# Value loads issued in lots of four, two and two within the chunk that uses them

## What was changed

The loads of a chunk's values were issued in two lots of four: the first at the end of the chunk before, the second right behind the chunk's first exponential. Now all eight are issued in the chunk itself: four behind its first exponential, two behind the second staging copy, two at the end, behind the second exponential, the third copy and the write of the staged values. The first staging copy moves ahead of the first exponential. In chunk 0 the first exponential moves ahead of the second lot of loads.

```diff
--- before.py
+++ after.py
@@ -521,26 +521,26 @@
             load_values(0, range(0, 4))
             stage_heads(3)
             write_values(3)
+            exps(0, 0)
             load_values(0, range(4, REGIONS))
-            exps(0, 0)
             stage_heads(AHEAD)
             exps(0, 1)
             write_values(AHEAD)
             act.wait_ge(vb_zero[1], 1)
-            load_values(1, range(0, 4))
             for k in range(1, NC):
                 later = k + AHEAD
-                exps(k, 0)
-                load_values(k, range(4, REGIONS))
                 if later < NC:
                     stage_head(later, 0)
+                exps(k, 0)
+                load_values(k, range(0, 4))
+                if later < NC:
                     stage_head(later, 1)
+                load_values(k, range(4, 6))
                 exps(k, 1)
                 if later < NC:
                     stage_head(later, 2)
                     write_values(later)
-                if k + 1 < NC:
-                    load_values(k + 1, range(0, 4))
+                load_values(k, range(6, REGIONS))
 
             def copy_slots(u):
                 act.wait_ge(xg_tr, u + 1)
```

## The computation

```python
xn = layernorm(x)                                  # (4, 1024, 128)
Q, K, V = [(xn @ W.T).reshape(b, s, 16, 8) for W in (Wq, Wk, Wv)]
scores = einsum('bshd,bstd->bsht', Q, K) / sqrt(8)  # heads against heads, token by token
attn = softmax(scores, axis=-1)
a = einsum('bsht,bstd->bshd', attn, V).reshape(b, s, 128) @ Wfc.T
gate = softmax(xn @ Wg + bg)
top_scores, top = top_k(gate, 2)
experts = einsum('bteh,ehc->btec', relu(einsum('btc,ech->bteh', xn, W1) + b1), W2) + b2
f = sum(experts[top] * softmax(top_scores))
out = x + a + f
```

## Where the time went without the edit

| what | us |
|---|---|
| time, median of 3 runs (lowest to highest) | 313.78 (312.04 to 314.29) |
| the profiled execution: its own time | 314.31 |
| the profiled execution: its span | 312.6 |
| TensorE matmuls busy | 253.1 (81%) |
| VectorE busy | 170.5 (55%) |
| GpSimd busy | 154.3 (49%) |
| ScalarE busy | 81.4 (26%) |
| ScalarE's issue of value loads (L484) on the chain that ended last | 4.3% of the span |

### Profiler output for the unedited kernel

One profiled execution on the slowest core, in us unless ns is written; L12 is line 12 of the kernel. 1 busy time (PEld: TensorE's weight loads), 2 busy tenths in 40 slices (PEclk: granted clock), 3 DMA queues, 4 the chain that ended last, 5 costly groups with the idle time before them and its releaser, 6 DMA issues.

```text
span 312.6 us, 8198 instructions
## 1 busy us (share of the span) xinstructions
PE 253.1 (81%) x3225; PEld 212.4 (68%) x3225; DVE 170.5 (55%) x434; ACT 81.4 (26%) x179; POOL 154.3 (49%) x171
## 2 busy tenths in 40 slices
PE   0399768995989986967989999999999999998000
PEld 0259334654478776856879989999999999997000
DVE  7993874452335687762364445454544454544094
ACT  4533523221222001100323243242333333341000
POOL 4837527777777777200035446463464635545300
PEclk9999998998699999997899999999999999999655
DMA  5995688969798878586967677786877879761398
GB/s 179 412 374 102 137 172 186 225 161 205 180 218 222 192 198 220 163 276 161 93 172 258 222 247 251 257 254 215 274 239 247 264 231 289 224 200 44 127 380 323
DMA packets 90197, 68.76 MB, mean 220 GB/s; under 512 B 65216, under 2 KB 74944, under 8 KB 90160
## 3 DMA queue, kind: packets, MB, share of 16 engines
q1 hardware_dynamic: 75648, 54.88, 62.6%
q0 software_dynamic: 4320, 9.15, 8.3%
q10 hardware_dynamic: 10192, 4.21, 5.6%
HBM read 43.61 MB, written 24.61 MB: 218 GB/s over the span
## 4 chain that ended last, share of the span: by engine, by line
PE 59%; DMA 13%; DVE 9%; SPq 6%; ACTq 5%; issue 4%; ACT 2%; POOL 1%; POOLq 0%; DVEq 0%
PE ps L989 19%; PE ps L998 19%; PE ps L875 5%; PE ps L860 5%; PE ps L893 4%; ACTq L484 4%; DMA vb<-ybuf 3%; DMA o_heads<-on 3%; DMA stage<-slots 3%; PE ps L849 2%; PE ps L979 2%; DMA qkv<-stage 2%; SPq L286 2%; DMA vb<-qkv 1%; ACT stage L461 1%
## 5 line engine op out<-in xcount | busy, mean ns | idle before, releaser
L441 POOL DMA_INDIRECT ybuf<-ex,dst_of x71 | 68.0, 957 | 96.4 <-DVE ex L815 82.3
L417 POOL DMA_INDIRECT slots<-xrow,slot x64 | 61.6, 963 | 24.7 <-issue 19.2
L989 PE MATMUL ps<-dif,wb 128*128 128x256 f32 (+1 forms) x320 | 70.6, 364 | 1.8 <-DVE xrow L787 1.2
L998 PE MATMUL ps<-wb,xrow 128*128 128x128 f32 x568 | 69.8, 275 | 0.0
L998 PEld LDWEIGHTS ps<-wb,xrow 128*128 128x128 f32 x568 | 66.6, 192 | 0.7
L989 PEld LDWEIGHTS ps<-dif,wb 128*128 128x128 f32 x320 | 54.5, 194 | 8.4 <-issue 2.1
L556 ACT ACTIVATE xrow<-ps,wb 128x256 f32<-128x256 f32 (+1 forms) x80 | 31.7, 447 | 83.6 <-PE ps L989 83.6
L787 DVE TENSOR_SCALAR xrow<-ps,wb 128x256 f32<-128x256 f32 (+1 forms) x80 | 32.6, 450 | 32.1 <-PE ps L989 32.1
L893 PE MATMUL ps<-vb,etz 128*32 128x72 f32 x1024 | 34.2, 302 | 5.4 <-DVE etz L739 2.8
L893 PEld LDWEIGHTS ps<-vb,etz 128*32 128x32 f32 x1024 | 31.8, 127 | 9.7 <-DVE etz L739 6.9
L875 PE MATMUL ps<-qk 64*32 64x128 f32 x1024 | 32.7, 394 | 4.5 <-ACT stage L464 3.1
(11 more groups left out here) (124 smaller groups left out, 196.4 us busy)
## 6 DMA issues: line engine op xcount, KB each, us to landing
wb<-in_wpack SPq DMA_DIRECT2D x40, 578.0 KB, 4.2
slots<-xg SPq DMA_DIRECT2D x1, 4795.0 KB, 20.6
qkv<-stage SPq DMA_DIRECT2D x17, 256.0 KB
qk<-qkv SPq DMA_DIRECT2D x64, 64.0 KB
vb<-ybuf SPq DMA_DIRECT2D x8, 512.0 KB, 6.8
xg<-slots SPq DMA_DIRECT2D x31, 128.0 KB, 4.2
xt<-in_x SPq DMA_DIRECT2D x4, 512.0 KB, 6.8
vb<-qkv ACTq DMA_DIRECT2D x64, 32.0 KB
```

Of the source, the lines that this page charges most:

```text
L417: pool.indirect_dma_start(out=slots, out_offset=bass.IndirectOffsetOnAxis(ap=slot[:, k, t:t + 1], axis=0), in_=xrow[:, t, :], in_offset=No ...
L441: pool.indirect_dma_start(out=ybuf, out_offset=bass.IndirectOffsetOnAxis(ap=dst_of[:, at + n:at + n + 1], axis=0), in_=ys[:, u % RING, n, ...
L989: mm(p_h[j][:, 0:n], wb[:, r, w1_at + j * P:w1_at + (j + 1) * P], xgT[:, r, 0:n], start=True, stop=True).then_inc(h_mm, 1)
L998: last = mm(p_y[u % 2][:, n * DM:(n + 1) * DM], hT[:, r, j, n * P:(n + 1) * P], wb[:, r, w2_at + j * DM:w2_at + (j + 1) * DM], start=(j == ...
```

## Expected

The prediction took the ring of attention chunks, tight in the last ones, as the bound, with late values delaying the weighing: 11.4 + 4 - 2.7 - 5.8, about 7 us slower, so 321 us, range 313.5 to 328 us.

## On the chip

The edit cost 4.3% of the run time.

The changed kernel takes 326.55 us (median of 4 runs, 324.69 to 327.93) against 313.96 us for the kernel before, measured with it (4 runs, 312.04 to 314.29). The ratio is 1.0432, with a 95% interval of 1.0384 to 1.0479: 12.6 us slower. Medians here take in every execution; ratios and intervals leave out those over 1.5% above the fastest of their kernel.

What follows compares the result with a forecast made beforehand.

Steps and rivals of the forecast that it cites:

- to the first expert tile: TensorE's idle time of 1.76 us before the first expert tile, forecast to be given back.
- Chunks 1 to 3: Weighing in chunks 1 to 3: other TensorE work hides part of the delay, leaving 4 us of loss.
- The early copy: Chunks 1 to 3: first copy ahead of the loads saves TensorE's 0.88 us wait, 0.9 us a chunk, 2.7 us.
- Chunk 4's delay: Chunk 4: VectorE's work on the expert tables should hide the later weighing, so no loss was counted.
- Chunks 5, 6 and 7: Last chunks: weighing starts 5.2 us after the exponential's start, not 1.44 us; 3.8 us more each, together 11.4 us.
- the ring: Attention chunks: exponential, transpose, weighing, next second scores, their maximum and difference, next exponential; 9.1 us from chunk 6 to 7.
- The gain at the first chunk: First chunk: starts without eight loads ahead of it, giving back about 2 us.
- The expert tiles: Expert tiles: some 2 us given back because expert rows already lie ready.
- The way in which the change could have won: Loads land within 2.5 us, ScalarE's queue runs 2 to 3 us a chunk faster: 310 us; faster by over 1%: 0.12.

## Review

### Why the prediction was right in its direction and where its terms were off

The main cause: two of each chunk's eight value loads are issued behind the second exponential, too late for the weighing of the values, which follows that exponential within 1.4 to 2.1 us in the last chunks of the kernel before. TensorE's idle time ahead of the weighing grew from 5.4 to 26.3 us. With those two loads moved back ahead of the exponential and everything else left as changed, the kernel took 315.4 us instead of 326.55; with those two loads moved behind it as the only change, it took 323.5 us instead of 314.0.

That the values would become the last thing the weighing waits for, and that a slowdown follows, was forecast and is what the runs show. The forecast time, 321 us, was 5.55 us too low. By place, in the two profiled executions (us; measured is how much later the changed kernel gets through that part than the one before):

| where | forecast | measured |
|---|---|---|
| up to the weighing of chunk 0 | -2 | 2.45 |
| chunks 1 to 3, less the gain by the early copy | 1.3 | 6.65 |
| chunk 4, to the first exponential of chunk 5 | 0 | -2.29 |
| from there to the weighing of chunk 7 | 11.4 | 8.37 |
| to the first expert tile | -1.76 | -1.97 |
| expert tiles | -2 | -0.81 |
| sum | 6.9 | 12.4 |

- **Chunks 1 to 3** are the step that failed most: 4 us of loss, a count with no row behind it, less 2.7 us for the earlier copy. The weighing came 5.5 to 8.0 us behind the exponential, not 2.2 to 3.7 us. In chunk 3 a third copy and a write stand between the exponential and the last two loads, whose issue starts 1.63 us behind the start of the exponential; it lasts 2.80 us, and the weighing starts 3.54 us later. TensorE's other work hid less than was thought. With the two loads of chunks 4 to 7 moved back ahead of the exponential already, moving those of chunks 1 to 3 as well was worth 6.65 us in the time too (322.05 to 315.4 us); that it is the same figure is chance.
- **The early copy** was to save 0.88 us in each of three chunks. That figure is the wait for the copy in chunk 3 alone; in chunks 1 and 2 of the kernel before it was 0.63 and 3.47 us:

```profile
62.37 1.12 PE L860 MATMUL ps<-xnT,wqkv 128*128 128x512 f32 x2 [0.63 <-ACT stage L461]
...
77.02 2.08 PE L860 MATMUL ps<-xnT,wqkv 128*128 128x512 f32 x2 [3.47 <-ACT stage L461]
```

After the change one wait of 0.88 us is left of the three, but TensorE then stands ahead of the weighing instead, and the gain wasn't paid: with the first copy put back behind the first exponential and its four loads, the time was 324.0 us, no longer than with it early. Only with the late loads moved ahead of the second exponential does a gain in these chunks show: chunk 4 is then weighed at 103.59 us instead of 107.95 us. How much of that is the copy's, and how much comes from the other lots, no run separates.
- **Chunk 4's delay** was to be hidden behind VectorE's work on the expert tables. It was, and 2.3 us of the earlier delay with it: against the kernel before, the weighing of chunk 3 came 9.10 us later, that of chunk 4 11.12 us and the first exponential of chunk 5 only 6.81 us (115.58 to 122.39 us). With the two loads moved back ahead of the second exponential in chunks 4 to 7 alone, chunk 4 was weighed 4.88 us earlier, but that exponential came only 2.28 us earlier, about the 2.16 us by which chunk 3 was early already.
- **Chunks 5, 6 and 7** were forecast to lose 3.8 us each, 11.4 us together. The weighing's distance from the exponential grew by 2.93, 2.29 and 3.18 us, 8.4 us together. The sum added the whole exponential, 0.63 us, ahead of the issue, but the issue starts 0.06 to 0.07 us behind the start of the exponential, in the kernel before as well (129.22 and 129.29 us): that is 1.7 us of the 3.0 us. Another 0.8 us is the distance before, taken as chunk 6's 1.44 us for all three (1.63, 1.44 and 2.09 us). The issue of two loads, put at 1.3 us, took 1.04, 2.08 and 0.78 us, 1.3 us in the mean; from its end to the weighing it was 3.46, 1.59 and 4.42 us, 3.2 us in the mean, against 3.3 us forecast. That these means came out so close is partly luck, as the single values are far apart. The values weren't wholly outside the ring before, either: in chunk 5 the weighing already waited for a load last, by 0.26 us (transpose until 121.24, weighing from 121.50 us).
- **The gain at the first chunk** didn't come. In the run with all of a chunk's loads ahead of its second exponential, whose clock at the start was that of the kernel before, chunk 0 was weighed at 57.59 us against 57.44 us. The rows of the kernel before have the reason: the loads were issued until 48.39 us, and the first exponential then still waited for VectorE. Four of the eight loads stand ahead of it in the changed kernel, too.

```profile
45.92 2.47 ACTq L484 DMA_DIRECT2D vb<-qkv  x4
49.29 0.63 ACT L490 ACTIVATE ex<-dif 128x512 f32<-128x512 f32 x1 [3.82 <-DVE dif L732]
```

- **The expert tiles.** The idle time before the first of them was used up (1.76 us to none), as forecast. The 2 us from expert rows lying ready didn't come: from the first transposed rows to the third expert tile it took 10.67 us before and 10.33 us after, and up to the end of the span 0.81 us were gained.

The way in which the change could have won, by loads landing within 2.5 us and an early gain that outweighs the late loss, had both parts against it: of chunks 5 to 7 only chunk 6's last load came that fast (1.59 us), and the early chunks lost time.

So the loss in the last chunks was forecast 3.0 us too large and that in the early chunks 5.35 us too small, chunk 4 hid 2.3 us more than was counted, and some 3 us of gains didn't come. With the 2.45 us by which the profiled execution was late at chunk 0, where TensorE had run at the lower clock for a while (28 to 36 us) ahead of anything that the change moves, these add up to the difference. Terms that were off both ways cancelled in part, so the forecast is nearer to the measured time than its terms are.

The lesson is in the Trainium skill, "DMA: Bandwidth & Descriptors", section "Rules for kernel authors": issue the DMA early, compute, and wait on its semaphore late, so that its fixed setup cost overlaps. The runs agree: moving the same two loads ahead of the exponential that precedes their use gave back 11.2 us.

### What to carry to other kernels

A load that is issued from a compute engine's instruction stream must be placed by what consumes it: count back from the consumer the time to issue all that stands ahead of it on that engine, and the time to land. In the last three chunks here that was 0.8 to 2.1 us for two loads and 1.6 to 4.4 us until the consumer ran; with all eight loads in a row the issue took up to 5.3 us, and the consumer ran up to 5.8 us after its end. A consumer that waits for all pieces starts with the last one, so the last piece of a split load is the one to place first. And a gain on a path that isn't the last to end shows only after the wait that hides it is gone: here chunk 4 was weighed 4.4 us earlier than in the kernel before once the two loads were ahead of the exponential, and 11.1 us later with them behind it.

### What the runs showed of the hardware that was not expected

The issue of one 32 KB value load on ScalarE's queue took from 308 ns to 2,622 ns in the kernel before, with a median of 522 ns, and from 308 ns to 2,225 ns in the changed one, with a median of 450 ns. So the issue of two loads took 0.78, 1.04 or 2.08 us in three chunks of the changed kernel that look alike. And one stretch of the same work ahead of the change, 20 to 36 us, had a mean granted clock of 1.00, 1.00, 0.89, 0.89, 0.79 and 0.74 in the six profiled executions; in the last of these TensorE came to its next small sum 2.3 us later than in the kernel before (39.30 against 36.98 us).
